# Sorted keys of a segment softmax brought once, its lane flags from single keys, and the last expert's sort pieces moved into the next stage

## What was changed

The softmax's keys are loaded once, with two more columns, by 16 DMAs issued in the scores' stage; the three shifted views are slices of that one tile. The flag that says a lane is one segment throughout comes from its first and last key instead of a minimum over the lane. The last expert gets no sort pieces and each other one 22 instead of 24, which leaves 60 for `gat_tables`. The rest makes room in SBUF or drops an unused conversion (`att` in two tiles, `tmp` a view of `ging`, a shorter `iotaf`, the later indices in `dst_i`).

```
@@ experts, gpsimd
-                    final.scatter(pool, 24)
+                    if e + 1 < NE:
+                        final.scatter(pool, 22)
@@ gat_scores, sync
                 for c in range(ROWS):
                     bring(c)
                 mix.load(sp)
+                keys.bring(sp)
@@
+class Keys:
+    def __init__(self, nc, ctx, keys_t):
+        m = Mem(nc, ctx, "keys")
+        self.raw = m.sb("raw", [P, SL + 2])
+        self.keys_t, self.landed = keys_t, m.sem("landed")
+
+    def bring(self, sp):
+        for o, first, count in ((0, 0, SL), (2, SL - 2, 2)):
+            v = self.keys_t[o:EP + o].rearrange("(s n) -> s n", s=SEG)[:, first:first + count]
+            for h in range(H8):
+                sp.dma_start(self.raw[h * SEG:(h + 1) * SEG, o + first:o + first + count], v).then_inc(self.landed, 16)
+
+    def here(self, dve):
+        dve.wait_ge(self.landed, 16 * 2 * H8)
@@ segment_softmax
-        raw = m.sb("raw", [P, 3, SL])
-        fac = m.sb("fac", [P, 1])
+        fac = m.sb("fac", [P, 4])
-            @block.sync
-            def _(sp):
-                for o in range(3):
-                    v = keys_t[o:EP + o].rearrange("(s n) -> s n", s=SEG)
-                    for h in range(H8):
-                        sp.dma_start(raw[h * SEG:(h + 1) * SEG, o, :], v).then_inc(loaded, 16)
-                    pe.transpose(rows[0:1, P:2 * P], fac[:, :], k.ident[:, :]).then_inc(summed, 1)
+                    pe.transpose(rows[0:1, P:2 * P], fac[:, r:r + 1], k.ident[:, :]).then_inc(summed, 1)
-                dve.wait_ge(loaded, 16 * 3 * H8)
-                v = [raw[:, o, :] for o in range(3)]
+                keys.here(dve)
+                v = [keys.raw[:, o:o + SL] for o in range(3)]
-                c.then(dve.tensor_scalar(last[:, :], same_next[:, :], -1.0, 1.0, ALU.mult, ALU.add))
+                c.mark(dve.tensor_scalar(last[:, :], same_next[:, :], -1.0, 1.0, ALU.mult, ALU.add))
+                c.mark(dve.tensor_tensor(fac[:, 2:3], v[0][:, 0:1], v[1][:, SL - 1:SL], ALU.is_equal))
+                c.mark(dve.tensor_tensor(fac[:, 1:2], v[1][:, 0:1], v[2][:, SL - 1:SL], ALU.is_equal))
+                c.mark(dve.tensor_tensor(fac[:, 3:4], v[1][:, 0:1], v[2][:, SL - 1:SL], ALU.is_equal))
+                dve.wait_ge(steps, c.n)
+                c.then(dve.tensor_scalar(fac[:, 0:1], fac[:, 2:3], -1.0, BIG, ALU.add, ALU.mult))
-                    c.then(dve.tensor_tensor_scan(run[:, way], keepers[:, way], add[:, way], start, *ops))
-                    dve.tensor_reduce(fac[:, :], keepers[:, :], AX.X, ALU.min).then_inc(rowed, 1)
+                    dve.tensor_tensor_scan(run[:, way], keepers[:, way], add[:, way], start, *ops).then_inc(rowed, 1)
@@ gat_tables, vector (and room in SBUF)
-        tmp = m.sb("tmp", [P, KD, D])
+        tmp = ging[:, :, :].rearrange("p n g -> p (n g)")[:, 0:KD * D].rearrange("p (c d) -> p c d", c=KD)
+        share = m.sb("share", [P, D])
+                dve.wait_ge(folded, 1)
                 c.mark(dve.tensor_copy(k.src_i[:, :], k.srcf[:, :]))
-                c.mark(dve.tensor_scalar(k.dst_i[:, :], k.key[:, :], -1.0, 0.0, ALU.add, ALU.max))
```

More of the change, by code:

```diff
@@ L98, in _ @@
                 c.mark(dve.tensor_copy(k.iota16[:, :], row[:, :]))
-                c.mark(dve.tensor_copy(k.iotaf[:, :], row[:, :]))
+                c.mark(dve.tensor_copy(k.iotaf[:, :], row[:, 0:EC + R]))
                 c.mark(dve.tensor_copy(k.lane[:, :], k.lane_i[:, :]))
@@ L128, in keep @@
     k.iota16 = m.sb("iota16", [P, N], F16)
-    k.iotaf = m.sb("iotaf", [P, N])
+    k.iotaf = m.sb("iotaf", [P, EC + R])
     k.lane_i = m.sb("lane_i", [P, 1], I32)
@@ L1502, in product_lots, with gat_scores @@
     return lots
-def gat_scores(nc, k, a, xl_t, nxr, att, local_t, alpha, kept_t, xt, x2, qt, v):
+def gat_scores(nc, k, a, xl_t, nxr, att, local_t, keys, alpha, kept_t, xt, x2, qt, v):
     with ExitStack() as ctx:
@@ L1647, in _, with segment_softmax @@
                     dve.tensor_tensor(weighed, weighed,
-                                      att[:, 1, :].rearrange("p (h c) -> p h c", c=HC).unsqueeze(1).broadcast_to([P, LOT, H8, HC]),
+                                      att[:, :].rearrange("p (h c) -> p h c", c=HC).unsqueeze(1).broadcast_to([P, LOT, H8, HC]),
                                       ALU.mult).then_inc(multd, 1)
                 total(LOTS - 1)
-def segment_softmax(nc, k, keys_t, alpha):
+class Keys:
[10 more added lines that the diff above has]
+        dve.wait_ge(self.landed, 16 * 2 * H8)
+def segment_softmax(nc, k, keys, alpha):
     with ExitStack() as ctx:
         m = Mem(nc, ctx, "seg")
-        raw = m.sb("raw", [P, 3, SL])
         same_prev = m.sb("same_prev", [P, SL])
@@ L1674, in segment_softmax @@
         col = m.ps("col", [P, D])
-        loaded, steps, turned, brought, rowed, summed, colled, shifted, exped = (m.sem(x) for x in (
-            "loaded", "steps", "turned", "brought", "rowed", "summed", "colled", "shifted", "exped"))
+        steps, turned, brought, rowed, summed, colled, shifted, exped = (m.sem(x) for x in (
+            "steps", "turned", "brought", "rowed", "summed", "colled", "shifted", "exped"))
         QB = -(-BS // 4)
@@ L1881, in _ @@
                 sp.dma_start(w[:, 1, :, :], chunks(a["L1_gnn_W_r"])).then_inc(wr_in, 16)
-                for f in range(2):
-                    sp.dma_start(att[:, f, :], shared).then_inc(att_in, 16)
+                for to in (att, share):
+                    sp.dma_start(to[:, :], shared).then_inc(att_in, 16)
                 sp.dma_start(w[:, 0, :, :], chunks(a["L1_gnn_W_l"])).then_inc(wl_in, 16)
@@ L2012, in _ @@
                 dve.wait_ge(att_in, 32)
-                c.mark(dve.tensor_scalar(att[:, 1, :], att[:, 1, :], 0.8, None, ALU.mult))
-                c.then(dve.tensor_scalar(att[:, 0, :], att[:, 0, :], 0.2, None, ALU.mult))
+                c.mark(dve.tensor_scalar(att[:, :], att[:, :], 0.8, None, ALU.mult))
+                c.then(dve.tensor_scalar(share[:, :], share[:, :], 0.2, None, ALU.mult))
                 dve.wait_ge(wl_in, 16)
-                c.then(dve.tensor_tensor(tmp[:, :, :], w[:, 0, :, :], att[:, 0, :].unsqueeze(1).broadcast_to([P, KD, D]), ALU.mult))
+                c.then(dve.tensor_tensor(tmp, w[:, 0, :, :], share[:, :].unsqueeze(1).broadcast_to([P, KD, D]), ALU.mult))
                 dve.tensor_reduce(wal[:, :, :].rearrange("p c h -> p (c h)"),
-                                  tmp[:, :, :].rearrange("p c (h e) -> p (c h) e", e=HC), AX.X, ALU.add).then_inc(folded, 1)
+                                  tmp.rearrange("p c (h e) -> p (c h) e", e=HC), AX.X, ALU.add).then_inc(folded, 1)
                 for n in range(H):
@@ L2055, in layer1_gnn @@
         alpha = m.sb("alpha", [P, NB * H8])
+        keys = Keys(nc, ctx, keys_t)
         xl_t = nc.dram_tensor("gat_left", (N, XR), F32).ap()
@@ L2059, in layer1_gnn @@
             ms = Mem(nc, scoring, "gats")
-            att = ms.sb("att", [P, 2, D])
+            att = ms.sb("att", [P, D])
             nxr = ms.sb("nxr", [P, 3, NG, D], BF16)
             gat_tables(nc, k, a, att, total, x1, xn, xt, xl_t, nxr, keys_t, local_t, final)
-            gat_scores(nc, k, a, xl_t, nxr, att, local_t, alpha, kept_t, xt, x1, x, xn)
-        segment_softmax(nc, k, keys_t, alpha)
+            gat_scores(nc, k, a, xl_t, nxr, att, local_t, keys, alpha, kept_t, xt, x1, x, xn)
+        segment_softmax(nc, k, keys, alpha)
         gat_sum(nc, k, a, xl_t, kept_t, alpha, tail)
@@ L2691, in program @@
         final = Sorted(nc, ctx)
-        slot_i, weight_i, token_i = m.sb("slot_i", [P, NT], I32), m.sb("weight_i", [P, NBK], I32), m.sb("token_i", [P, NL], I32)
+        slot_i, weight_i, token_i = m.sb("slot_i", [P, NT], I32), k.dst_i[:, 0:NBK], k.dst_i[:, NBK:NBK + NL]
         rows_t = nc.dram_tensor("tile_rows", (N, D), F32).ap()
```

## What the kernel has to compute

```
# layer 0 FFN: expert choice, 8 experts, 256 tokens each
new_x = zeros.at[chosen].add(gate * expert(x[chosen]))
# layer 1 GNN: attention over edges and self loops
x_l = (x @ W_l).reshape(n, 8, 64);  x_r = (x @ W_r).reshape(n, 8, 64)
alpha = einsum(leaky_relu(x_l[src] + x_r[dst], 0.2), att)
ea = exp(alpha - segment_max(alpha, dst)[dst])
w = ea / max(segment_sum(ea, dst)[dst], 1e-16)
out = segment_sum(w * x_l[src], dst) + bias
```

## Baseline

| | before |
|---|---|
| time, median of 3 | 2266.76 us (2264.94 to 2268.07) |
| profiled execution | 2261.18 us, span 2259.2 us |
| granted TensorE clock, mean | 0.865 of full |
| busy: PE / DVE / ACT / POOL | 71% / 70% / 36% / 53% |
| POOL, sort pieces (L466), 264 | 268.0 us busy, 1015 ns each |
| SP issues, keys for the softmax (L1685), 24 | 1573.0 to 1584.8 us |

### Its profile

The page is one execution under the profiler, slowest core; times in us unless marked ns, Lnnn a source line. Parts: engine busy times, 40 slices in busy tenths (PEclk is TensorE's granted clock), DMA queues, the critical chain, the costliest instruction groups (busy, mean ns, idle before and its releaser), DMA issues. The chain is left out here.

```text
span 2259.2 us, 25981 instructions
## 1 busy us (share of the span) xinstructions
PE 1613.4 (71%) x6760; PEld 844.2 (37%) x6800; DVE 1589.2 (70%) x2918; ACT 803.7 (36%) x3567; POOL 1197.8 (53%) x1109
## 2 busy tenths in 40 slices
PE   5897799679634999946789885595009999536562
PEld 2443244444333556524334353232004444234331
DVE  7968964877865212207299999978687999857775
ACT  5537844512200111101177777666000000235442
POOL 0087777860067677764167677753005555136652
PEclk9899999679856999978889999899557999768876
DMA  4000000000062467412388888877208999258884
GB/s 158 1 2 2 2 2 1 2 6 1 1 224 94 161 231 244 148 19 90 133 276 291 274 273 283 268 236 194 38 0 276 310 309 312 94 200 304 293 288 168
DMA packets 137745, 350.54 MB, mean 155 GB/s; under 512 B 33903, under 2 KB 34159, under 8 KB 137226
## 3 DMA queue, kind: packets, MB, share of 16 engines
q0 software_dynamic: 69504, 178.12, 26.2%
q1 hardware_dynamic: 68122, 171.04, 21.6%
HBM read 290.82 MB, written 58.25 MB: 155 GB/s over the span
## 5 line engine op out<-in xcount | busy, mean ns | idle before, releaser
L647 POOL DMA_INDIRECT edge_low<-final_low,l_low_at x264 | 304.0, 1152 | 185.4 <-DVE l_low_at L945 105.2
L1483 POOL DMA_INDIRECT score_left<-gat_left,k_src_i x272 | 308.7, 1135 | 137.2 <-issue 58.3
L466 POOL DMA_INDIRECT edge_final<-final_low,final_at_i x264 | 268.0, 1015 | 212.3 <-PEq L262 119.3
L1603 ACT ACTIVATE score_spare<-score_prod 128x65 f32<-128x65 f32 x1088 | 262.7, 243 | 66.1 <-DVE score_prod L1647 66.1
L1586 PE MATMUL score_z<-gats_nxr,score_hot 128*128 x790 | 200.2, 393 | 103.4 <-DVE score_prod L1643 94.1
L1797 POOL DMA_INDIRECT agg_left<-gat_left,k_src_i x136 | 135.5, 996 | 235.7 <-ACTq L1780 138.0
L1830 PE MATMUL agg_acc<-agg_wx,agg_to 128*128 128x512 f32 x544 | 236.5, 598 | 0.0
L1603 ACT ACTIVATION_READ_ACCUMULATOR score_spare<-score_prod 128x1 f32 x1088 | 203.4, 187 | 0.0
L1643 DVE TENSOR_TENSOR score_prod<-score_left,score_z 128x1024 f32<-128x1024 f32 x136 | 165.5, 1217 | 39.5 <-DMA score_left<-gat_left,k_src_i 21.5
L1810 DVE TENSOR_TENSOR agg_wx<-agg_left,gat_alpha 128x1024 f32<-128x1024 f32 x136 | 165.7, 1218 | 7.3 <-DMA agg_left<-gat_left,k_src_i 7.3
L1647 DVE TENSOR_TENSOR score_prod<-score_prod,gats_att 128x1024 f32<-128x1024 f32 x136 | 165.6, 1218 | 0.0
(11 more groups left out here) (594 smaller groups left out, 3128.6 us busy)
## 6 DMA issues: line engine op xcount, KB each, us to landing
gat_kept<-score_left SPq DMA_DIRECT2D x68, 520.0 KB, 4.6
agg_left<-gat_kept SPq DMA_DIRECT2D x68, 520.0 KB, 4.5
moew_w<-in_L_ffn_W SPq DMA_DIRECT2D x16, 2048.0 KB
sig_w<-in_tile_table SPq DMA_DIRECT2D x8, 2048.0 KB, 14.8
score_row<-edge_local SPq DMA_DIRECT2D x34, 256.0 KB, 5.1
tile_out<-tile_y SPq DMA_DIRECT2D x24, 256.0 KB, 5.4
score_left<-gat_left,k_src_i POOLq DMA_INDIRECT x272, 4.7
edge_low<-final_low,l_low_at POOLq DMA_INDIRECT x264, 2.1
```

Source lines behind the costliest of these rows:

```text
L466: pool.indirect_dma_start(out=self.table, out_offset=bass.IndirectOffsetOnAxis(ap=self.at_i[:, c:c + 1], axis=0), in_=self.low[:, c, :], i ...
L647: pool.indirect_dma_start(out=low_t, out_offset=bass.IndirectOffsetOnAxis(ap=low_at[:, c:c + 1], axis=0), in_=low[:, c, :], in_offset=None ...
L1483: pool.indirect_dma_start(out=left[:, n % RING, u, :], out_offset=None, in_=table, in_offset=bass.IndirectOffsetOnAxis(ap=k.src_i[:, LOT * ...
L1603: i = act.activation(spare[:, h, :], prod[:, n % PRODS, 1, h, :], ACT.Copy, accum_out=alpha[:, out(n, 1)][:, h:h + 1])
```

## On the chip

The kernel now needs 0.50% less time.

The changed kernel takes 2255.5 us (median of 8 runs, 2247.42 to 2259.36) against 2265.85 us (8 runs) for the kernel before: a ratio of 0.9950, 95% interval 0.9933 to 0.9968, or 10.4 us faster (interval 7 to 15 us). The profiled execution took 2249.41 us (span 2247.6 us, before 2259.2 us), at a mean granted TensorE clock of 0.866 of full (before 0.865).

A forecast was written before the change was run, and what follows sets the result against it. The prediction summed a chain of stages with a barrier after each, the vector engine bounding the softmax and GpSimd late in the experts: -27.8 + 7 + 5 = -16 us, giving 2251 us, range 2241 to 2261.

The forecast's parts named there:

- Softmax, 27.8 us less: Segment softmax: no 18.86 us idle for key copies, four 2.42 us reductions replaced by operations of about 0.7 us; 27.8 us go.
- Experts, the tables start near 1000 us: Experts: without sort pieces ahead, the last accumulating scatter is issued near 985.5, so the tables start about 21 us earlier.
- Tables, 7 us later: Attention tables: 60 pieces at 1.26 us end near 1078, key row copies start near 1101; stage ends some 7 us later.
- Scores, 5 us longer: Scores: one copy of the keys queued ahead of the third row costs about 6 us, counted as 5.
- The feared way to a slower kernel: Tables: pieces at 1.6 us beside table work add 20 us, score start slips by 10; time near 2275 us; slower 0.05.

## Afterwards

### Why the prediction was right in its direction and where it was off

The main cause of the outcome: the softmax loses 28.3 us, and about half of that (13.8 us) is paid back in the stage that makes the attention tables, because the 60 sort pieces now left there end 32.3 us later than the 22 did and everything behind them follows. With the pieces' move alone in the old kernel it was 8 us slower (2277.45 against 2269.49 us). With the changed kernel and the pieces back in their old places it took 2250.32 us, and with 24 instead of 22 beside the first seven experts, still none beside the last, 2238.47 us. The forecast of -16 us was the sum of three terms: -27.8 for the softmax, +7 for the tables, +5 for the scores. The term of the tables was too small.

- **Softmax, 27.8 us less: right.** It was reckoned as 18.9 us of waiting for keys plus four reductions of 2.42 us, less small operations. Measured 28.3 us, from 133.6 to 105.3 between the softmax's first copy and the sum's first product. With the flags alone exchanged in the old kernel that stretch was 124.6 us and the kernel 9.0 us faster, so 9.0 of the 28.3 belong to the flags; the other 19.3 are left for the keys by subtraction, and no run had the keys alone. TensorE's turn of the scan's last column, which now follows the scan at once, cost nothing: the vector engine waits 0.68 us for it in both kernels.
- **Experts, the tables start near 1000 us: right.** The forecast was that the last accumulating scatter, freed of the pieces ahead of it, would wait only for its own output. It is issued at 987.4 instead of 1007.1, and the next stage starts at 1001.4 instead of 1021.7. That all of this start would be lost again was forecast too.
- **Tables, 7 us later: the mis-sized term.** It measured 13.8 us in the two traces compared here, and 11.5 us between the means of three traces with 22 pieces in the stage and three with 60. The difference of 6.8 us in the pair is made up as follows. The start was 1.4 us later than assumed. The 60 pieces were taken at 1.26 us each with a small extra, 78 us; they took 82.7 (1001.42 to 1084.15), mainly because one of them now meets the vector engine's 4.42 us addition of the residual and lasts 4.81 us instead of 0.96. The other way went the work between the last piece and the key row's copies: 24.4 us were carried over from the kernel before and it took 20.8, since before the vector engine was still at splits and at that addition until 1059.6, 7.7 us after the last piece, while now it has them behind it and waits only 4.2 us for the pairs to come in. So the copies began at 1104.9 instead of near 1101. Two slips in the working made the forecast smaller still: 1078 plus 24.4 is 1102.4 and not 1101, and the step from 1092.5 to 1101 is 8.5 and not 7. The last 1.4 us come from TensorE, which had been taken to follow as before. It idles 15.19 us for the keys and later 13.21 us until the vector engine has freed a bank of its output memory; the granted clock is 0.64 over 1075 to 1088 and 0.63 over 1092 to 1105, in the two waits. Its next sixteen table products take 8.53 us (7.13 before), at 0.81 over the 9 us from 1106, a mean between the levels of 1.2 and 2.4 GHz; before it was 1.00, all at 2.4 GHz.

```profile
1088.99 3.53 PE L1937 MATMUL gatt_bank<-k_ident,k_key 128*16 128x128 f32 x16 [15.19 <-DVEq L2043]
1105.73 0.39 PE L1937 MATMUL gatt_bank<-k_ident,k_key 128*16 128x128 f32 x1 [13.21 <-DVEq L2063]
1106.56 8.53 PE L195 MATMUL gatt_bank<-gatt_w,x_xt 128*128 128x512 f32 x16 [0.44 <-DVEq L2063]
```

  The timeline of TensorE in the changed kernel above shows both waits. Before, where it came without a wait from the table products to the keys, it set the pace itself:

```profile
1091.80 2.02 PE L1920 MATMUL gatt_bank<-k_ident,k_key 128*16 128x128 f32 x17
1094.14 7.13 PE L195 MATMUL gatt_bank<-gatt_w,x_xt 128*128 128x512 f32 x16 [0.33 <-DVEq L2046]
```

  These sixteen products take 7.13 us in all three traces with 22 pieces in the stage and 8.5 to 9.1 us in all five with 46 or 60. That the bound passed from TensorE to "last piece, then the vector engine" is shown twice: 14 pieces fewer in this stage brought its end 16.8 us forward, and 9.5 us of vector work put ahead of the wait for the pairs shortened it by 10.4 us.
- **Scores, 5 us longer: the size came out, the reason only in part.** The reason given was that one copy of the keys ahead of it in the queue would hold the third row of local indices back by about 6 us. The row did come late: the vector engine waits 8.07 us for it, before 0.34. But its way from issue to landing was not longer (15 us against 17.6). What came late was its issue, since SP took 10.42 us to issue the sixteen copies ahead of it:

```profile
1130.60 10.42 SPq L1667 DMA_DIRECT2D keys_raw<-edge_keys  x16
1141.06 0.42 SPq L1536 DMA_DIRECT2D score_row<-edge_local  x1
```

  In the kernel before:

```profile
1118.13 2.01 SPq L1535 DMA_DIRECT2D score_row<-edge_local  x1
```

  That is 12.9 us after the scores' first gather, where before it was 3.8. In single traces the scores took 461.4, 463.2, 465.6 and 467.5 us in four kernels with the copies at the start and 456.4, 458.0 and 460.2 in three without, so about 6 us more on the mean. Nor would another place have saved it: with the same copies issued one by one in the middle of the scores the row was on time (0.27 us), but the vector engine was busy 6 us less over the 100 us in which they ran, and the kernel was not shown to be faster (2254.44 us). So the copies cost about 6 us at either place, beside gathers that hold the DMA engines at a share of 0.87. Whether it is their bytes or their form (16 partitions each) was not tried, and that a third of the old 18.9 us gave nearly this size was luck.
- **Sum.** In the two traces -28.3 + 13.8 + 5.0 is -9.5 us at the start of the sum; the 2.1 us that go after it are within that part's spread (550.5 to 556.1 us in eight traces). With the means over several traces, 11.5 for the tables and 6 for the scores, it is about -11 us, against 10.4 us in the times. So the measured 10.4 us against the 16 forecast are, all but a little, the tables' term. The feared way to a slower kernel, pieces at 1.6 us, did not come: they took 1.38 us each on the mean (82.7 / 60).

### What to carry to other kernels

When background work in small pieces is moved to let one stage end sooner, find what waits for the last piece and its slack. Here the 38 pieces added took 52.6 us against a start 20.3 us earlier, so the last piece ended 32.3 us later. Of these, 16.3 us were covered by the next engine's wait, which had been the slack, and 3.6 by work that could move ahead of the last piece; the rest, and 1.4 us of slower products, was the loss. Move the pieces to where an engine has time: at the last expert 24 pieces held GpSimd up, while two more beside each of the seven earlier ones cost nothing. With none at the last expert GpSimd still waited 4.69 us there, so by these rows (1.26 us a piece) an estimated three could have stayed; that was not run. And a copy moved off the critical path into a stage that keeps the DMA engines busy is not free there: 19 us of waiting went, about 6 came back.

### What the runs showed of the hardware

In the changed kernel GpSimd's indirect scatters ("pieces"), 0.96 us each in most places, stretch when the vector engine runs a long operation with two inputs in SBUF (the on-chip memory that both engines read). One such operation is the addition of 128x4096 elements:

```profile
1035.88 4.42 DVE L2039 TENSOR_TENSOR x_x<-x_x,x_xn 128x4096 f32<-128x4096 f32 x1
```

It began 0.45 us before this piece, which ended 0.84 us after it (1041.14 against 1040.30):

```profile
1036.33 4.81 POOL L466 DMA_INDIRECT edge_final<-final_low,final_at_i  x1 [0.31 <-issue]
```

A shorter product with two inputs, and the reduction with one input right behind it:

```profile
1020.79 2.29 DVE L2033 TENSOR_TENSOR gatt_ging<-gatt_w,gatt_share 128x2048 f32<-128x2048 f32 x1
1023.11 2.29 DVE L2034 TENSOR_REDUCE gatt_wal<-gatt_ging 128x32 f32<-128x2048 f32 x1
```

The piece that the product met took 2.73 us and ended 0.83 us after it (at 1023.91, against 1023.08). The next one, beside the reduction, was not stretched:

```profile
1021.18 2.73 POOL L466 DMA_INDIRECT edge_final<-final_low,final_at_i  x1 [0.30 <-issue]
1024.21 0.96 POOL L466 DMA_INDIRECT edge_final<-final_low,final_at_i  x1 [0.31 <-issue]
```

With the pieces' move alone in the old kernel a piece that began 1.2 us after the addition took 4.08 us and again ended 0.84 us after it. In the kernel before, the same addition ran after the last piece and met none, but the product met one, which also took 2.73 us. The Trainium skill, page "SBUF — State Buffer", section "Who interferes with whom", states that a vector instruction with two SBUF inputs contends with a GpSimd instruction that reads SBUF, because the second input comes through the shared read interface, and that `tensor_reduce` does not contend on trn2; both agree with these rows. With 60 pieces in the stage the addition cost 3.85 us once. This does not account for every longer piece: the one at 1019.26, beside two one-input scalings of 0.41 us each, took 1.62 us, and what stretched it was not tried.
